# Two slots instead of one for the weight loads and transposes of an attention layer

**Trace summary.** The page is one execution under the profiler, slowest core; times in us unless marked ns, Lnnn a source line. Parts: engine busy times, 40 slices in busy tenths (PEclk is TensorE's granted clock), DMA queues, the critical chain, the costliest instruction groups (busy, mean ns, idle before and its releaser), DMA issues.

```text
span 7578.9 us, 72764 instructions; the slowest of 8 cores (7551.8 to 7578.9 us)
## 1 busy us (share of the span) xinstructions
PE 5929.2 (78%) x24410; PEld 2339.4 (31%) x24410; DVE 2548.4 (34%) x4118; ACT 1593.0 (21%) x2589; POOL 884.0 (12%) x772
## 2 busy tenths in 40 slices
PE   5677777777766999999999982554666769999999
PEld 1112222222212444444444331232111424444444
DVE  3555555555552112112211214324444221121121
ACT  4444444444430000000000000000665000000000
POOL 2333334433340000000000000000000000000000
PEclk6555555555557999999999985777676889999999
DMA  4434444333323335443544342242000433354334
GB/s 135 133 134 141 139 141 144 136 134 134 133 89 133 147 149 178 150 156 139 182 157 156 140 163 82 63 117 61 12 1 8 163 120 154 149 178 152 154 139 163
DMA packets 270488, 976.84 MB, mean 129 GB/s; under 512 B 111281, under 2 KB 119602, under 8 KB 170802
## 3 DMA queue, kind: packets, MB, share of 16 engines
q1 hardware_dynamic: 253138, 882.01, 32.7%
q10 hardware_dynamic: 16992, 90.19, 3.3%
HBM read 835.81 MB, written 136.31 MB: 128 GB/s over the span
## 4 chain that ended last, share of the span: by engine, by line
PE 63%; DVE 16%; issue 9%; DMA 9%; ACT 2%; POOL 1%; SPq 0%; DVEq 0%; POOLq 0%; ACTq 0%
PE f_pg L718 15%; PE f_pu L718 15%; PE f_py L922 14%; DVE q_whb L478 6%; PE q_psS L379 5%; PE q_psTH L381 4%; DMA cache_gu<-q_whb 2%; PE a_py L1600 2%; DVE a_dsm L1512 1%; PE a_pkv L1168 1%; DVE q_mm L465 1%; PE a_pq L1327 1%; DMA cache_wp<-q_whb 1%; DMA q_nat<-wgu 1%; DMA a_wnat<-wq 1%
## 5 line engine op out<-in xcount | busy, mean ns | idle before, releaser
L718 PE MATMUL f_pg<-f_xn,f_wgu 128*128 128x512 bf16 x5120 | 1141.4, 381 | 82.8 <-DVE f_xn L190 51.0
L922 PE MATMUL f_py<-f_h,f_wp 128*128 128x512 bf16 x5120 | 1125.5, 383 | 31.6 <-DVE f_h L736 13.9
L718 PE MATMUL f_pu<-f_xn,f_wgu 128*128 128x512 bf16 x5120 | 1131.2, 379 | 0.0
L503 POOL TENSOR_TENSOR q_tau<-q_mm,q_sig 128x512 bf16<-128x512 bf16 x768 | 883.8, 1151 | 1395.7 <-DVE q_mm L465 1317.1
L465 DVE TENSOR_TENSOR q_mm<-q_aT,q_psTH 128x512 bf16<-128x512 bf16 x768 | 528.2, 688 | 966.6 <-PE q_psTH L381 966.6
L733 DVE CAST f_u<-f_pu 128x512 bf16<-128x512 f32 x320 | 219.9, 687 | 1854.9 <-PE f_pu L718 1854.9
L379 PE MATMUL q_psS<-q_sg,sb_bsel 32*128 32x512 bf16 x768 | 446.6, 581 | 447.1 <-DVE q_whb L478 413.5
L718 PEld LDWEIGHTS f_pg<-f_xn,f_wgu 128*128 128x128 bf16 x5120 | 503.1, 98 | 697.9 <-issue 100.9
L922 PEld LDWEIGHTS f_py<-f_h,f_wp 128*128 128x128 bf16 x5120 | 502.5, 99 | 659.3 <-issue 71.2
L718 PEld LDWEIGHTS f_pu<-f_xn,f_wgu 128*128 128x128 bf16 x5120 | 501.0, 98 | 604.1
L349 PE MATMUL q_psT<-sb_idn,q_natb 128*128 128x128 bf16 x3072 | 445.2, 306 | 250.9 <-DVE q_natb L287 196.0
(11 more groups left out here) (149 smaller groups left out, 3504.8 us busy)
## 6 DMA issues: line engine op xcount, KB each, us to landing
f_wgu<-cache_gu SPq DMA_DIRECT2D x320, 1024.0 KB, 6.9
q_nat<-wgu SPq DMA_DIRECT2D x32, 4096.0 KB, 18.3
f_wp<-cache_wp SPq DMA_DIRECT2D x90, 1024.0 KB, 8.3
f_wp<-cache_wp ACTq DMA_DIRECT2D x70, 1024.0 KB, 8.3
cache_gu<-q_whb SPq DMA_DIRECT2D x64, 1024.0 KB, 6.8
q_nat<-wp SPq DMA_DIRECT2D x16, 4096.0 KB, 15.7
cache_wp<-q_whb SPq DMA_DIRECT2D x64, 512.0 KB, 4.7
a_xnsb<-xn SPq DMA_DIRECT2D x44, 512.0 KB, 4.2
```

Source lines behind the costliest of these rows:

```text
L503: g.tensor_mul(tauv[:, pp, :], mmv[:, pp, :], sigv[:, i, :]).then_inc(b.gE.h, 1)
L718: _li = t.matmul(ps[:, :], wguv[:, sl, gu, i, hs * 128:(hs + 1) * 128], xnv[:, i, :], start=(i == 0), stop=(i == NDC - 1))
L922: _li = t.matmul(ps_y[par][:, 0:TT], wpv[:, sl, j, :], hv[:, j, :], start=(j == 0), stop=(j == 63))
```

**Old kernel.**

| what | value |
|---|---|
| two timed runs | 7581.43 and 8286.81 us (median 7934.12) |
| the profiled execution | 7580.44 us |
| its span, slowest core | 7578.9 us (8 cores: 7551.8 to 7578.9) |
| granted TensorE clock, mean of each core | 0.776 to 0.779 |
| TensorE matmul busy | 5929.2 us (78%) |
| VectorE busy | 2548.4 us (34%) |
| ScalarE busy | 1593.0 us (21%) |
| chain that ended last | TensorE 63%, VectorE 16%, issue 9%, DMA 9% |
| in that chain: load of `a_wnat` from wq | 1% |
| stretch 4500 to 4577 us (wk, wv) | TensorE busy 25.77 us, VectorE 18.91 us, clock 0.60 |
| stretch 5010 to 5070 us (wq, q) | TensorE busy 38.65 us, VectorE 14.01 us, clock 0.80 |

**Computes.**

```
def _L0_attn_ref(x, wq, wk, wv, wo):
    H, HK, D, W, CAP = (16, 4, 128, 512, 20.0)
    ...
    q = (x @ wq.T).reshape(B, S, H, D)
    k = (x @ wk.T).reshape(B, S, HK, D)
    v = (x @ wv.T).reshape(B, S, HK, D)
    ...                                  # rope, window of 2 blocks, tanh cap, softmax
    return out @ wo.T

x = x + 0.5 * _L0_ffn_ref(_layernorm(x, axis=-1), L0_ffn_w_gate_up, L0_ffn_w_proj)
x = x + _L0_attn_ref(_layernorm(x, axis=-1), wq, wk, wv, wo)
x = x + 0.5 * _L0_ffn_ref(_layernorm(x, axis=-1), L0_ffn_w_gate_up, L0_ffn_w_proj)
```

**Modification.** Both weight stages work in units of 128 rows (1 MB a load) with two slots in the weight tile, a semaphore for each slot, and two PSUM tiles. Unit u + 2 is loaded into the slot of unit u, and its load is issued behind unit u's transposes. For wk and wv the second PSUM tile is another 128x2048 f32; for wq the 128x2048 tile becomes two of 128x1024, with 8 transposes and one copy to each. The units of wq are counted through all four blocks, so that the loads of a block's first two units stand ahead of the token tiles of the block before it. The diff, cut to its core:

```diff
-                ps_W = ew(nc.psum_tensor("a_ps_W", [128, 2048], F32))
+                ps_W = [ew(nc.psum_tensor(f"a_ps_W{k}", [128, 2048], F32))
+                        for k in range(2)]
...
+                def emit_wl(u):
...
+                    sl = u % 2
+                    wns = b.ds(f"wnat{sl}")
+                    @blk.sync
+                    def _(sy, nm=nm, r=r, sl=sl, u=u, wns=wns, wf=wnat_free[sl]):
+                        if wf > 0:
+                            sy.wait_ge(b.tE.h, wf)
...
+                        sy.dma_start(out=wnatv[:, sl, :],
+                                     in_=d[nm].rearrange("(r p) dd -> r p dd",
+                                                         p=128)[r]
+                                     ).then_inc(wns.h, 16)
...
+                emit_wl(0)
+                emit_wl(1)
+                for u in range(len(units)):
...
+                        t.wait_ge(n_dl[0], n_dl[1])
+                        if pf > 0:
+                            t.wait_ge(b.vE.h, pf)
+                        for i in range(16):
+                            _li = t.transpose(ps_W[sl][:, i * 128:(i + 1) * 128],
+                                        wnatv[:, sl, i * 128:(i + 1) * 128],
+                                        C["idnf"][:, :])
...
+                    wnat_free[sl] = t_tr
+                    emit_wl(u + 2)
...
-            ps_W2 = e2b(nc.psum_tensor("a_psW2", [128, 2048], F32))
+            ps_W2 = [e2b(nc.psum_tensor(f"a_psW2{k}", [128, 1024], F32))
+                     for k in range(2)]
...
+            def emit_wql(g):
+                if g >= 16:
+                    return
+                sl = g % 2
+                wns2 = b.ds(f"wnat2{sl}")
+                @blk.sync
+                def _(sy, g=g, sl=sl, wns2=wns2, wf=wnat2_free[sl]):
...
+                    if wf > 0:
+                        sy.wait_ge(b.tE.h, wf)
+                    sy.dma_start(out=wnat2v[:, sl, :],
+                                 in_=d["wq"].rearrange("(g p) dd -> g p dd",
+                                                       p=128)[g]
+                                 ).then_inc(wns2.h, 16)
...
+            emit_wql(0)
+            emit_wql(1)
             for ec in range(4):
-                for rp in range(2):
...
+                for r in range(4):
+                    g = 4 * ec + r
+                    sl = g % 2
+                    for hh in range(2):
+                        q2 = (2 * g + hh) % 2
...
+                            for i in range(8):
+                                _li = t.transpose(ps_W2[q2][:, i * 128:(i + 1) * 128],
+                                            wnat2v[:, sl, hh * 1024 + i * 128:hh * 1024 + (i + 1) * 128],
...
+                        if hh == 1:
+                            wnat2_free[sl] = t_tr
+                            emit_wql(g + 2)
...
+                            v.tensor_copy(wqTv[:, 8 * hh:8 * (hh + 1), r * 128:(r + 1) * 128],
+                                          ps_W2[q2][:, :].rearrange("p (i f) -> p i f", f=128)
+                                          ).then_inc(b.vE.h, 1)
```

More of the change, by code:

```diff
@@ L1018, in emit_attn @@
                 wnat = ew(nc.sbuf_tensor("a_wnat", [128, 2 * 2048], F32))
-                ps_W = ew(nc.psum_tensor("a_ps_W", [128, 2048], F32))
+                ps_W = [ew(nc.psum_tensor(f"a_ps_W{k}", [128, 2048], F32))
+                        for k in range(2)]
                 wnatv = wnat[:, :].rearrange("p (r f) -> p r f", r=2)
-                psW_free = [0]
-                wnat_free = [0]
-                for nm, dstv in (("wk", wkTv), ("wv", wvTv)):
-                    for rp in range(2):
[L1026 to L1062, removed]
@@ new lines, in emit_attn @@
+                psW_free = [0, 0]
+                wnat_free = [0, 0]
+                units = [(nm, dstv, r) for nm, dstv in (("wk", wkTv), ("wv", wvTv))
+                         for r in range(4)]
+                n_dls = {}
+                def emit_wl(u):
+                    if u >= len(units):
+                        return
+                    nm, dstv, r = units[u]
+                    sl = u % 2
[4 more added lines that the diff above has]
+                            sy.wait_ge(b.tE.h, wf)
+                        if u == 0:
+                            b.wait_bar(sy, b.bar())
+                        sy.dma_start(out=wnatv[:, sl, :],
+                                     in_=d[nm].rearrange("(r p) dd -> r p dd",
+                                                         p=128)[r]
+                                     ).then_inc(wns.h, 16)
+                    wns.inc(16)
+                    n_dls[u] = (wns.h, wns.n)
@@ new lines, in emit_attn, with _ @@
+                emit_wl(0)
+                emit_wl(1)
+                for u in range(len(units)):
+                    nm, dstv, r = units[u]
+                    sl = u % 2
+                    @blk.tensor
+                    def _(t, sl=sl, n_dl=n_dls[u], pf=psW_free[sl]):
+                        t.wait_ge(n_dl[0], n_dl[1])
[5 more added lines that the diff above has]
+                                        C["idnf"][:, :])
+                        _li.then_inc(b.tE.h, 1)
+                    t_tr = b.tE.inc()
+                    wnat_free[sl] = t_tr
+                    emit_wl(u + 2)
+                    @blk.vector
+                    def _(v, r=r, sl=sl, t_tr=t_tr, dstv=dstv):
+                        v.wait_ge(b.tE.h, t_tr)
+                        v.tensor_copy(dstv[:, :, r * 128:(r + 1) * 128],
+                                      ps_W[sl][:, :].rearrange("p (i f) -> p i f", f=128)
+                                      ).then_inc(b.vE.h, 1)
+                    psW_free[sl] = b.vE.inc()
@@ L1245, in emit_attn @@
             ps_q = [e2b(nc.psum_tensor(f"a_pq{k}", [128, 512], F32)) for k in range(2)]
-            ps_W2 = e2b(nc.psum_tensor("a_psW2", [128, 2048], F32))
+            ps_W2 = [e2b(nc.psum_tensor(f"a_psW2{k}", [128, 1024], F32))
+                     for k in range(2)]
             ps_T3 = e2b(nc.psum_tensor("a_psT3", [128, 2048], BF16))
-            psW2_free = [0]
-            wnat2_free = [0]
+            psW2_free = [0, 0]
+            wnat2_free = [0, 0]
             q_free = [0, 0]
@@ L1255, in emit_attn @@
             a2_bar = b.bar()
-            for ec in range(4):
[L1258 to L1273, removed]
+            wq_dls = {}
@@ new lines, in emit_wql @@
+            def emit_wql(g):
+                if g >= 16:
+                    return
+                sl = g % 2
+                wns2 = b.ds(f"wnat2{sl}")
+                @blk.sync
+                def _(sy, g=g, sl=sl, wns2=wns2, wf=wnat2_free[sl]):
+                    if g == 0:
+                        b.wait_bar(sy, a2_bar)
+                    if wf > 0:
[4 more added lines that the diff above has]
+                                 ).then_inc(wns2.h, 16)
+                wns2.inc(16)
+                wq_dls[g] = (wns2.h, wns2.n)
@@ L1275, in _ @@
+            emit_wql(0)
+            emit_wql(1)
+            for ec in range(4):
+                for r in range(4):
[3 more added lines that the diff above has]
+                        q2 = (2 * g + hh) % 2
                         @blk.tensor
-                        def _(t, r2=r2, n_dl=n_dl):
+                        def _(t, sl=sl, hh=hh, q2=q2, n_dl=wq_dls[g],
+                              pf=psW2_free[q2]):
                             t.wait_ge(n_dl[0], n_dl[1])
[L1278 to L1281, removed]
+                            if pf > 0:
+                                t.wait_ge(b.vE.h, pf)
+                            for i in range(8):
+                                _li = t.transpose(ps_W2[q2][:, i * 128:(i + 1) * 128],
+                                            wnat2v[:, sl, hh * 1024 + i * 128:hh * 1024 + (i + 1) * 128],
@@ L1284, in emit_attn, with _ @@
                         t_tr = b.tE.inc()
-                        wnat2_free[0] = t_tr
+                        if hh == 1:
+                            wnat2_free[sl] = t_tr
+                            emit_wql(g + 2)
                         @blk.vector
-                        def _(v, r=r, t_tr=t_tr):
+                        def _(v, r=r, hh=hh, q2=q2, t_tr=t_tr):
                             v.wait_ge(b.tE.h, t_tr)
-                            v.tensor_copy(wqTv[:, :, r * 128:(r + 1) * 128],
-                                          ps_W2[:, :].rearrange("p (i f) -> p i f", f=128)
+                            v.tensor_copy(wqTv[:, 8 * hh:8 * (hh + 1), r * 128:(r + 1) * 128],
+                                          ps_W2[q2][:, :].rearrange("p (i f) -> p i f", f=128)
                                           ).then_inc(b.vE.h, 1)
-                        psW2_free[0] = b.vE.inc()
+                        psW2_free[q2] = b.vE.inc()
                 v_wq = b.vE.n
```

**Predicted.** The prediction saw no engine as the bound, with TensorE, VectorE and weight loads taking turns. Savings of 27 + 46 + 9 = 82 us took 7580 us to 7498 us, 8 times in 10 between 7455 and 7540.

**After the run.** New time over old: 0.9913, so faster.

The changed kernel ran at 0.9913 of the time before, 95% interval 0.9891 to 0.9935: 0.9% faster, and clear of noise. Its median over all runs is 7511.22 us; leaving out executions in which a die ran at a lower clock, as cores 0 to 3 did in the profiled one, the medians are 7583 us before and 7508 us after, so 75 us are gone. The shortest times are 7580.21 and 7504.56 us.

A forecast was written before the change was run, and what follows sets the result against it.

The forecast's parts named there:

- wk/wv part: Stage loading, transposing and copying wk and wv: 5.3 + 8 x 4.5 + 2.3 = 44 us, 27 us saved.
- The bound: Where the change acts, no engine is the limit: TensorE, VectorE and the weight load take turns.
- First wq block: Start of the q part, first of four wq blocks: about 9 us saved.
- The later wq blocks: Three wq blocks after the first, first load to first projection: 23 us against 38.5, 15.5 us saved three times.
- The later blocks of the changed kernel: Their 23 us: 4 x 3.65 of transposes, 1.5 for the third unit, some 7 new from the delayed activation load.
- Nothing later gave the gain back: After these stages: nothing later has slack to absorb the 82 us saved.
- The rival: All 56 projection groups run at 5.32 us, not 3.63: 95 us return, 7593 us; slower by over 2% has chance 0.02.

**Where the prediction failed, and why its sum came near.**

The forecast was 7498 us from 7580, 82 us less, by more than the noise but inside 2%; the change brought 75 us, from 7583 to 7508 us. The main cause of the measured outcome: in the two stages that load, transpose and copy wk, wv and wq, loads and copies now run while TensorE transposes. These stages took 337.3 us before and take 264.4 us now, 73 us less. Both halves of the change are needed: the early loads alone, with one PSUM tile, cut the stages to 299.5 us (38 less), the second PSUM tile alone, with the loads left as they were, to 293.8 us (43 less). Their sum of 81 is above the 73 of both, since the two waits partly hide one another: with the early loads alone TensorE waits 10.6 us for weight loads, but with the second PSUM tile added 34.2 us, as it now reaches the next load sooner.

The nearness of the sum is in part luck. The main step that failed counted 21 us too much, and errors the other way made up for half of it: the stages' 73 us are 82, less 21, plus 12 (later blocks shorter than forecast in the changed kernel) and 3 (wk/wv part), less 4 (projections, taken as unchanged), to within the rounding.

Point by point:

- The bound, right. No engine was the limit: before, 81.7 us of the stages were waits for weight loads and 41.0 us waits for copies; now they are 34.2 and 4.7 us.
- wk/wv part, forecast 27 us saved, measured 30.4 (70.8 to 40.4). The term used 3.65 us for 16 transposes all through and an estimate of 5.3 us for a load of 1 MB. The loads of wk and wv landed in medians of 5.8 and 5.2 us on core 6 and of 5.7 and 5.9 on core 4, so that estimate was only a little low; what made the stage shorter than forecast is that its 128 transposes took 21.2 us, and not 8 x 3.65 = 29.
- First wq block, forecast 9 us without a working, measured 8.6 (37.4 to 28.8), with a wait of 8.2 us for tokens in it.
- The later wq blocks, forecast 15.5 us each, 46 in all; measured 9.7, 10.2 and 17.6, 37.5 in all. **This is the step that failed**: the length of such a block in the kernel before, and with it the idle time that could be won. The prediction put a block at "about 38.5 us between its first load and its first projection", 10.48 us of it the load. But that load did not begin when TensorE went idle. It was issued behind the last token load, while two tiles of the block before were still being projected. The chain of waits follows the load and passes over this work. Three rows from the timeline of the kernel before, core 5, show it (start us, duration us, engine, instruction, idle time and what ended it):

```profile
5015.98 1.10 SPq L1265 DMA_DIRECT2D a_wnat<-wq  x1
...
5016.31 7.10 PE L1327 MATMUL a_pq<-a_wqT,a_xnsb 128*128 128x512 bf16 x32 [0.86 <-DVE a_qtm L1336]
...
5026.71 2.78 PE L1280 MATMUL a_psW<-sb_idnf,a_wnat 128*128 128x128 f32 x16 [3.30 <-DMA a_wnat<-wq]
```

  The load began at 5015.98, TensorE projected until 5023.4, and only 3.30 us of the 10.48 were lost in waiting for it. The gap was 31 us, not 38.5: 7 us counted as savings three times that were never lost, 21 us in all.
- The later blocks of the changed kernel, forecast 23 us each: 14.6 us of transposes, 1.5 for a load and a new wait for tokens of "some 7 us", as their load now stands behind a weight load that waits for the block's last transpose. The mechanism was right: in the second block that weight load was issued at 5000.46 us and the token load behind it at 5000.90, and TensorE waited. But the wait comes at blocks 1 to 3 (24.3 us in sum) and not at the fourth, which has no prefetch behind it. Core 6 of the changed kernel, the first projections of the second and the fourth block:

```profile
5009.14 9.58 PE L1356 MATMUL a_pq<-a_wqT,a_xnsb 128*128 128x512 bf16 x31 [8.76 <-DMA a_xnsb<-xn]
...
5118.40 6.85 PE L1356 MATMUL a_pq<-a_wqT,a_xnsb 128*128 128x512 bf16 x31 [1.69 <-DVE a_wqT L1319]
```

  The measured gaps are 21.5, 20.9 and 14.3 us, 12 us less than forecast in sum. Even the first two came near by errors that cancel: in the second block of core 6 the transposes took 9.7 us and not 14.6, and the waits 12.3 us and not 8.5.
- Nothing later gave the gain back: right. The stretches outside the two stages are the same within 2 us.
- The rival, a clock so low in all 56 projection groups that 95 us come back, did not come. The 32 projection tiles of the q part took 138.6 us against 134.9, and the median granted clock of cores 4 to 7 rose from 0.778 to 0.782. A small piece of it is there: the 31 matmuls behind the token wait above take 9.58 us and begin at a granted clock of 0.50 (5009.2 to 5011.0 us), those of the fourth block take 6.85 us at 1.00 (5118.5 to 5125.0 us). The kernel before had slow starts too (8.75 us for 32 matmuls in its second block), and the loss is only 4 us.

Not in the forecast at all: the transposes themselves take 60.7 us instead of 77.3, 17 of the 73 us. In the wk/wv part they went from 26.3 us to 21.2; with the second PSUM tile alone they took 23.1, with the early loads alone 26.7. So there the early loads by themselves do not raise the clock, taking out the 2.54 us breaks does, and both together do most. In the q part, where an early load also lets the first transposes follow the projections at once, either half alone brings 51.1 us down to about 45, and both to 39.5. The Trainium skill, "TensorE: Matmul & The Clock Gate", section "What's actually happening", says that the array runs at half clock until activity lifts the gate; the mean granted clock in the wk/wv part, 0.60 with the early loads alone, 0.68 with the second PSUM tile alone and 0.77 with both (one core of each), agrees.

**What to carry to other kernels.**

Before a row of the chain of waits is counted as time to be won, look in the timeline at what the waiting engine did meanwhile: only the idle time in its own row's bracket is lost in waiting. In this kernel the loop of load, transpose and copy wanted both a second source slot and a second PSUM tile: each alone gave over half of what both gave, and both gave less than their sum. Whoever prefetches on a queue that also carries small, urgent loads should see what now stands ahead of them, and whether the bytes, not the order, are the limit. A wait can also cost more than its length, when the work behind it starts at the lower clock.

**What was not expected of the hardware.**

A token tile (512 KB) is half the size of a weight load (1 MB), but it does not take half the time: 4.2 us at the median in the kernel before, against 5.2 to 5.9 us for a weight load in the wk/wv part of the changed one (medians of cores 4 and 6). The view of DMA traffic of core 6 of the changed kernel over 5001 to 5009 us, in 40 slices, covers the rest of the two weight loads that are prefetched for the third block, and then token tiles:

```profile
GB/s 410 410 451 369 410 410 164 82 369 246 532 369 410 369 451 369 492 328 369 389 179 283 277 292 291 291 256 221 223 213 216 222 216 216 218 250 206 202 229 227
DMA packets 3843, 2.42 MB, mean 303 GB/s; under 512 B 3660, under 2 KB 3660, under 8 KB 3660
```

Up to 5005.2 us, 1.51 MB move at a mean of 361 GB/s, nearly all of it weights; behind that the token tiles move at a mean of 239 and at about 220 at the end. 3660 of the 3843 packets are under 512 B: a token tile is read in rows of 128 bf16 values, 256 bytes. So the first token tile stands behind 1.5 MB of weights, and is itself slow. This fits with what came of issuing the token tiles ahead of the weights: the tiles no longer waited, but the weights behind them did, and under half of the wait was won. That the short rows are the reason for the lower rate was not tested. The Trainium skill, "DMA: Bandwidth & Descriptors", section "Specifications", puts the least transfer for full rate at 512 B; the two rates here agree, though no run with longer rows was made.
